# Second-layer attention values and sums in four column tiles, and two expert products of the next batch placed ahead of its one-hot

## The diff under test

1. `up0(0)` and `up0(1)` of the next step are split. Their products with `xt_b` (`up_ahead`) are issued in the step before: chunk 0 after the transposes of the next batch's `xn_a` and ahead of its queries and of the wait for the one-hot, chunk 1 behind the one-hot's transposes. The one-hot products stay in the next step. Since banks 2 and 3 are then occupied, logits and one-hot move to banks 5 and 7. The load of `w1` is waited for earlier.
2. C's product is turned round: weights are the value block or a 0/1 block `head_sum` (128 x 32), and the transposed probabilities stream, so that each head group writes 32 partitions of the bank. Values come out already transposed, and the sums come out repeated to the same shape. `out_t1` is gone on TensorE and on ScalarE; the reciprocal is of 128x128 instead of 128x16.
3. VectorE takes the statistics of the next batch's x (`norm_stats_a`) behind `xn_b` instead of ahead of it.
4. `out1(0)` goes ahead of A's output product, `down0(5)` ahead of `values1(2)`, and where no C runs, `down0(6)`, `down0(7)` and the bias product go ahead of the transposes of `xn_b`.

```diff
-VW = H0 * HD1 + H0
-PV, OT, OUT = slice(0, NG1 * VW), slice(144, 272), slice(272, 400)
+GW = P // NG1
+VAL, SUM, OUT = slice(0, P), slice(P, 2 * P), slice(2 * P, 3 * P)
...
+LOGITS0_BANK, OHT_BANK = 5, 7
...
-                nc.vector.tensor_copy(vblk1[:, :, :, H0 * HD1:VW], spread(spread(C["head4"], 1, NB), 2, NG1))
+                nc.vector.tensor_copy(head_sum[:].rearrange("p (h d) -> p h d", h=H0), spread(C["head4"], 2, HD1))
...
-                    pv = bank[tile_bank[j]][:, PV].rearrange("p (c v) -> p c v", c=NG1)
                     dve.wait_ge(sem["pv_psum1"], NJ * c + j + 1)
-                    link(nc.vector.reciprocal(inv1[:, j % 2].rearrange("p (c h) -> p c h", c=NG1),
-                                              pv[:, :, H0 * HD1:VW]), "C")
-                    tt(o1[:, j % 2].rearrange("p (c h d) -> p c h d", c=NG1, h=H0),
-                       pv[:, :, 0:H0 * HD1].rearrange("p c (h d) -> p c h d", h=H0),
-                       spread(inv1[:, j % 2].rearrange("p (c h) -> p c h", c=NG1), 3, HD1), ALU.mult).then_inc(
-                           sem["o_ready1"], 1)
+                    link(nc.vector.reciprocal(inv1[:, j % 2], bank[tile_bank[j]][:, SUM]), "C")
+                    tt(ot1[:, j % 2], bank[tile_bank[j]][:, VAL], inv1[:, j % 2], ALU.mult).then_inc(
+                        sem["ot_ready1"], 1)
...
                     norm_stats(SB, a, "B", 1.0, LN_EPS, xb[:, a % 2])
-                    if a + 1 < NB:
-                        norm_stats_a(a + 1)
...
                     norm_apply(SB, a, "B", xn_b, xb[:, a % 2])
+                    if a + 1 < NB:
+                        norm_stats_a(a + 1)
...
+                def up_ahead(i, k):
+
+                    mm(bank[2 + k][:], w1[:, k], xt_b[:, i % 2], True, False)
...
                     if k >= 2:
                         pe.wait_ge(sem["h_ready"], NC0 * b + k - 1)
-                    mm(bank[2 + k % 2][:], w1[:, k], xt_b[:, b % 2], True, False)
+                        mm(bank[2 + k % 2][:], w1[:, k], xt_b[:, b % 2], True, False)
                     mm(bank[2 + k % 2][:], flat(notsel[:, k * 4:(k + 1) * 4]), oht[:, b % 2], False, True).then_inc(
                         sem["h_psum"], 1)
...
                     for g in range(NG1):
-                        last = mm(bank[tile_bank[j]][:, g * VW:(g + 1) * VW], pt1[:, j % 2, cols(g)], vblk1[:, c, g])
+                        mm(bank[tile_bank[j]][g * GW:(g + 1) * GW, SUM], head_sum[:], pt1[:, j % 2, cols(g)])
+                    for g in range(NG1):
+                        last = mm(bank[tile_bank[j]][g * GW:(g + 1) * GW, VAL], vblk1[:, c, g], pt1[:, j % 2, cols(g)])
                     last.then_inc(sem["pv_psum1"], 1)
-
-                def out_t1(j):
-                    if CC:
-                        pe.wait_ge(sem["o_ready1"], NJ * c + j + 1)
-                        nc.tensor.transpose(bank[tile_bank[j]][:, OT], o1[:, j % 2], ident).then_inc(sem["ot_psum1"], 1)
...
+                if not CC:
+                    down0(6)
+                    yt_products()
                 if A:
                     pe.wait_ge(sem["xn_ready_B"], a + 1)
                     transposes(bank[0], flat(xn_b[:]), NJ, "xt_psum_B")
-                down0(6)
+                if CC:
+                    down0(6)
                 out1(2)
-                out_t1(3)
...
                     if a + 1 < NB:
+                        norm_t0(a + 1)
+                    if first:
+                        pe.wait_ge(sem["w1_loaded"], 16)
+                    up_ahead(a, 0)
+                    if a + 1 < NB:
                         queries0(a + 1)
                     pe.wait_ge(sem["onehot_ready0"], a + 1)
-                    oht_psum = bank[2][:, OHT].bitcast(BF16)
+                    oht_psum = bank[OHT_BANK][:, OHT].bitcast(BF16)
                     for j in range(NJ):
                         last = nc.tensor.transpose(oht_psum[:, cols(j)], flat(oh0[:, j]), ident_b[:])
                     last.then_inc(sem["oht_psum"], 1)
+                    up_ahead(a, 1)
```

More of the change, by code:

```diff
@@ L136, in build @@
         kblk1 = sb("kblk1", [P, NB, H1, KEYS])
-        vblk1 = sb("vblk1", [P, NB, NG1, VW])
+        vblk1 = sb("vblk1", [P, NB, NG1, GW])
+        head_sum = sb("head_sum", [P, GW])
         mask_f = sb("mask_f", [1, P])
@@ L176, in build @@
         q1 = sb("q1", [P, SEQ])
-        max1, inv1 = (sb(n, [P, 2, H1]) for n in ("max1", "inv1"))
+        max1 = sb("max1", [P, 2, H1])
+        inv1 = sb("inv1", [P, 2, P])
         sh1, ex1 = (sb(n, [P, 2, SEQ]) for n in ("sh1", "ex1"))
@@ L182, in build @@
         pt1 = sb("pt1", [P, 2, SEQ])
-        o1, ot1 = (sb(n, [P, 2, P]) for n in ("o1", "ot1"))
+        ot1 = sb("ot1", [P, 2, P])
         eq1, cd1 = (sb(n, [P, NJ, E1]) for n in ("eq1", "cd1"))
@@ L314, in prepare_values1 @@
                     last = nc.gpsimd.tensor_tensor(
-                        vblk1[:, b, :, 0:H0 * HD1].rearrange("p c (h d) -> p c h d", h=H0),
+                        vblk1[:, b].rearrange("p c (h d) -> p c h d", h=H0),
                         val1[:, b].rearrange("p (c h d) -> p c h d", c=NG1, h=H0),
@@ L443, in probs_t1 @@
                         evacuate(pt1[:, j % 2], bank[tile_bank[j]][:], "pt_psum1", NJ * c + j + 1, "pt_ready1")
-                def out_t1(j):
-                    if CC:
-                        evacuate(ot1[:, j % 2], bank[tile_bank[j]][:, OT], "ot_psum1", NJ * c + j + 1, "ot_ready1")
                 spare(0)
@@ L481, in step @@
                     evacuate(pt0[:], bank[0][:], "pt_psum0", a + 1, "pt_ready0")
-                out_t1(0)
                 probs_t1(2)
@@ L485, in step @@
                 spare(5)
-                out_t1(1)
                 probs_t1(3)
@@ L489, in step @@
                 spare(6)
-                out_t1(2)
                 spare(7)
@@ L499, in step @@
                         evacuate(SA["xt"][:], bank[0][:], "xt_psum_A", a + 2, "xt_ready_A")
-                    evacuate(oht[:, a % 2], bank[2][:, OHT].bitcast(BF16), "oht_psum", a + 1, "oht_ready")
+                    evacuate(oht[:, a % 2], bank[OHT_BANK][:, OHT].bitcast(BF16), "oht_psum", a + 1, "oht_ready")
             pipeline(step)
@@ L726, in argmax0 @@
                     dve.wait_ge(sem["logits_psum0"], a + 1)
-                    link(tt(lg0[:], bank[2][:, LOGITS0].rearrange("p (j e) -> p j e", j=NJ),
+                    link(tt(lg0[:], bank[LOGITS0_BANK][:, LOGITS0].rearrange("p (j e) -> p j e", j=NJ),
                             spread(A1["route0_b"], 1, NJ), ALU.add), "B")
@@ L926, in wait_prepared @@
             def wait_prepared():
-                pe.wait_ge(sem["w1_loaded"], 16)
                 pe.wait_ge(sem["w2_loaded"], 16)
@@ L980, in spare, with norm_t0, queries0 @@
                             tile(i, i % RING, i // RING, i + 1 < SLOTS)
-                def queries0(i):
+                def norm_t0(i):
                     pe.wait_ge(sem["xn_ready_A"], i + 1)
                     transposes(bank[0], flat(xn_a[:]), NJ, "xt_psum_A")
+                def queries0(i):
                     pe.wait_ge(sem["xt_ready_A"], i + 1)
                     mm(bank[0][:], w0s[:, 0:P], SA["xt"][:]).then_inc(sem["q0_psum"], 1)
+                def up_ahead(i, k):
+                    mm(bank[2 + k][:], w1[:, k], xt_b[:, i % 2], True, False)
                 def up0(k):
@@ L1008, in down0, with yt_products @@
                     mm(bank[4][:], w2[:, k], ht[:, k], k == 0, False)
+                def yt_products():
+                    if B:
+                        down0(7)
+                        mm(bank[4][:], b2_split[:], oht[:, b % 2], False, True).then_inc(sem["yt_psum"], 1)
                 def scores1(j):
@@ L1059, in step @@
                 if first:
+                    norm_t0(0)
                     queries0(0)
@@ L1126, in step @@
                 up0(6)
+                out1(0)
                 if A:
@@ L1133, in step @@
                     last.then_inc(sem["out_psum0"], 1)
-                out1(0)
-                out_t1(1)
+                down0(5)
                 values1(2)
-                down0(5)
                 probs_t1(3)
@@ L1161, in step @@
                     for j in range(NJ):
-                        last = mm(bank[2][:, LOGITS0][:, j * E0:(j + 1) * E0], xt_b[:, a % 2, cols(j)], A1["route0"])
+                        last = mm(bank[LOGITS0_BANK][:, LOGITS0][:, j * E0:(j + 1) * E0], xt_b[:, a % 2, cols(j)], A1["route0"])
                     last.then_inc(sem["logits_psum0"], 1)
```

## The computation

```python
# A, then B, then C, then D
x = x + _L0_xattn_ref(_layernorm(x), ctx_1024, mask, ...)   # 4 heads of 32
x = x + _L0_ffn_ref(_layernorm(x), ...)                     # 32 experts of width 32, one per token
x = x + _L1_xattn_ref(_layernorm(x), ctx_1024, ctx_1024, ...)  # 16 heads of 8
x = x + _L1_ffn_ref(_layernorm(x), ...)                     # 8 experts of width 512, one per token

# B
routed_idx = jnp.argmax(x_flat @ router_w.T + router_b, axis=-1)
h = jax.nn.relu(x_flat @ w1 + b1); y = jax.nn.relu(h @ w2 + b2)      # per expert
out_flat = y_all[routed_idx, jnp.arange(n)]

# C
scores = jnp.einsum('bhqd,bhkd->bhqk', qh, kh) / jnp.sqrt(jnp.float32(d_k))
attn = jax.nn.softmax(scores, axis=-1)
out = jnp.einsum('bhqk,bhkd->bhqd', attn, vh)
return out.transpose(0, 2, 1, 3).reshape(B, S, H * d) @ w_o.T + b_o
```

## The kernel as it stood

| what | before |
|---|---|
| median of 3 runs (lowest to highest) | 274.71 us (274.08 to 276.95) |
| the profiled execution's own time | 273.9 us |
| its span | 272.0 us |
| mean granted TensorE clock | 0.973 |
| TensorE matmul busy | 230.9 us (85%) |
| VectorE busy | 162.4 us (60%) |
| ScalarE busy | 111.5 us (41%) |
| GpSimd busy | 89.6 us (33%) |
| chain that ended last | PE 62%, DVE 24%, ACT 5%, issue 3% |

### Profiler output for the unedited kernel

How to read it: one execution, slowest core, us unless ns; L and a number is a source line. 1 busy time by engine, 2 the same in 40 slices (tenths; PEclk the granted TensorE clock), 3 DMA queues, 4 the chain that set the end, 5 groups by cost and what they waited for, 6 DMA issues and landing times.

```text
span 272.0 us, 4346 instructions
## 1 busy us (share of the span) xinstructions
PE 230.9 (85%) x1316; PEld 159.8 (59%) x1316; DVE 162.4 (60%) x560; ACT 111.5 (41%) x210; POOL 89.6 (33%) x103
## 2 busy tenths in 40 slices
PE   7668789957999977998969988779999699999970
PEld 2345435443457653556634555556888698899960
DVE  3898722368274979285684556484866576455440
ACT  1110122323355323336314254345665346677630
POOL 4175301133110206110625032062362566444441
PEclk9999999999999999999988999999999869999996
DMA  6996999999999980000110001343010013232200
GB/s 226 411 430 235 247 238 242 263 234 255 232 230 270 255 206 29 0 2 0 39 40 0 2 33 44 98 120 91 30 61 19 15 62 98 59 89 80 77 13 0
DMA packets 26742, 34.51 MB, mean 127 GB/s; under 512 B 1857, under 2 KB 24517, under 8 KB 26466
## 3 DMA queue, kind: packets, MB, share of 16 engines
q1 hardware_dynamic: 24274, 25.55, 38.5%
q10 hardware_dynamic: 720, 5.55, 4.9%
q0 software_dynamic: 1728, 3.16, 3.5%
HBM read 12.01 MB, written 23.15 MB: 129 GB/s over the span
## 4 chain that ended last, share of the span: by engine, by line
PE 62%; DVE 24%; ACT 5%; issue 3%; DMA 1%; ACTq 1%; POOL 1%; SPq 0%; DVEq 0%; POOLq 0%
PE bank L879 55%; PE bank L889 5%; DVE sh L532 2%; DVE max L535 1%; DVE xn_c L628 1%; DMA x_a<-x_in 1%; DVE st_A L617 1%; DVE xn_d L628 1%; DVE oh L532 1%; DVE st_B L617 1%; PE bank L943 1%; ACT pt L397 1%; DVE x_b L532 1%; DVE xn_b L628 1%; ACT ex L438 1%
## 5 line engine op out<-in xcount | busy, mean ns | idle before, releaser
L325 POOL DMA_INDIRECT out<-x_a x30 | 29.4, 979 | 39.0 <-DVE x_a L639 37.7
L879 PE MATMUL bank<-xt_b,w 128*128 128x512 f32 x64 | 34.6, 624 | 2.8 <-ACT oht L397 2.8
L879 PE MATMUL bank<-ht,w 128*128 128x512 f32 x64 | 33.2, 603 | 0.0
L397 ACT ACTIVATE ht<-bank,pk 128x512 f32<-128x512 f32 x32 | 21.9, 683 | 20.5 <-PE bank L879 20.4
L535 DVE TENSOR_REDUCE max<-bank 128x16 f32<-128x512 f32 x20 | 13.6, 682 | 21.9 <-PE bank L879 21.8
L377 POOL DMA_INDIRECT sorted_tokens<-row,pos x16 | 15.7, 984 | 16.9 <-DVE pos L653 12.4
L438 ACT ACTIVATE ex<-sh 128x512 f32<-128x512 f32 x16 | 10.1, 630 | 26.8 <-DVE sh L532 26.7
L879 PEld LDWEIGHTS bank<-vblk,pt 128*128 128x128 f32 x128 | 16.0, 193 | 3.3 <-ACT pt L397 1.9
L397 ACT ACTIVATE pt<-bank 128x512 f32<-128x512 f32 x20 | 11.8, 591 | 13.2 <-PE bank L889 13.2
L879 PE MATMUL bank<-vblk,pt 128*128 128x36 f32 x128 | 15.9, 270 | 1.4 <-ACT pt L397 1.4
L879 PEld LDWEIGHTS bank<-xt_b,w 128*128 128x128 f32 x64 | 11.0, 195 | 10.1 <-issue 7.4
(11 more groups left out here) (207 smaller groups left out, 502.7 us busy)
## 6 DMA issues: line engine op xcount, KB each, us to landing
sorted_tokens<-empty_row SPq DMA_DIRECT2D x16, 1156.5 KB, 17.6
slot_in<-sorted_tokens SPq DMA_DIRECT2D x30, 128.5 KB, 2.1
fc<-fc_in ACTq DMA_DIRECT2D x1, 2048.0 KB, 10.0
proj<-proj_in ACTq DMA_DIRECT2D x1, 2048.0 KB, 14.4
w<-w_in ACTq DMA_DIRECT2D x2, 512.0 KB, 5.0
x_a<-x_in SPq DMA_DIRECT2D x1, 768.0 KB, 6.9
cst<-consts SPq DMA_DIRECT2D x1, 695.0 KB, 5.7
pk<-pack SPq DMA_DIRECT2D x1, 577.0 KB, 4.5
```

What stands on the lines that cost most here:

```text
L325: nc.gpsimd.indirect_dma_start(out=out_rows, out_offset=bass.IndirectOffsetOnAxis(ap=down[:, r, D:].bitcast(U32), axis=0), in_=down[:, r, ...
L397: nc.scalar.activation(dst, src, func, **kw).then_inc(sem[ready], 1)
L879: return nc.tensor.matmul(dst, lhsT, rhs, start=start, stop=stop)
```

## Timing with the edit

The kernel now needs 1.3% less time.

| what | before | after |
|---|---|---|
| median of 4 runs each (lowest to highest) | 274.95 us (274.08 to 276.95) | 271.0 us (270.5 to 272.14) |
| profiled execution, its span | 273.9, 272.0 us | 271.22, 269.4 us |
| mean granted TensorE clock | 0.973 | 0.963 |
| TensorE busy | 230.9 us | 228.4 us |
| VectorE busy | 162.4 us | 172.3 us |

The ratio after to before is 0.9873, 95% interval 0.9825 to 0.9922: faster by 1.3%, 4 us in the medians. TensorE gave up only 2.5 us of busy time, at a mean clock that was lower by 0.01; VectorE took on 9.9.

The account below looks back on a forecast made before the run. TensorE was taken to bound the steps' middles (62% of the chain), VectorE's chain their borders. Gains 3.5 + 1.5 + 2.5 = 7.5 us, less some 1.5 for VectorE collisions, gave 6 us: 268.7 us, range 263 to 275.5.

Parts of the forecast that it names:

- the products themselves: Second attention: eight passes, 1.08 us, become sixteen of 128 columns; with part overlap taken as 1.1 us, so zero gain.
- The side-by-side bound of the forecast: Second attention: sixteen passes would take 0.53 us if four ran side by side, 2.1 us one after another.
- the larger reciprocals: Second attention, on VectorE: the larger reciprocals were claimed to cost little; no size was given.
- the transposes and the waits for `o`: Second attention: sixteen transposes (1.05 us over eight passes) and waits for `o` (2.1 us) go: 4 us, 2.5 on the path.
- filling the border: Steps' borders: two expert products ahead fill nearly all of 7.9 us of TensorE idling, less 0.8 at the start; counted 3.5 us.
- the wait for `xn_b`: Where only B runs beside A: last down products fill this wait, 2.8 us at longest; with statistics off its path, 1.5 us.
- collisions: On VectorE: some 1.5 us taken off the summed gain of 7.5 us, leaving 6 us.
- The mechanism named against it: Steps with C and D: VectorE's chain from the logits stays as long, so filling returns as a longer wait for `xn_c`.
- the statistics of the next batch: Where only B runs beside A: statistics off the path of `xn_b`, counted within the 1.5 us for that wait.
- The way to the other side: Second attention: column tiles run one after another, 16 us more against 7 gained, about 282 us; slower by over 1%: 0.13.

Follow-up runs that it names:

- the attention part alone: The kernel before with only change 2 (values and sums in four column tiles, wide reciprocal, no transpose of `o`); second timing 272.75 us against 275.43, ratio 0.9883.
- the border part alone: The kernel after with change 2 undone and changes 1, 3 and 4 kept; 274.65 us against 275.56 for the kernel before, ratio 0.997.

## Review

### Why the prediction was right, and what in it was wrong

Forecast were 268.7 us, 6 us less; 271.0 was measured, 4 less. The main cause of the gain is the second attention's product in four column tiles: sixteen passes occupy TensorE for 0.58 us, up to the start of the next product, where eight had mostly occupied it for 0.81, and no transpose and ScalarE copy stand behind the division. With this part alone the kernel took 272.75 us against 275.43, and forced into one column tile the same passes spanned 1.94 us in place of 0.64 and the kernel took 285.8. Where "at one clock" stands below, a straight line through 52 executions of all kernels has taken out the part of the granted clock, 1.65 us for each hundredth of its mean; by it the whole change gave 4.5 us.

- Forecast that the products themselves cost as much as before, 1.1 us a tile, and so give nothing: this step failed. They spanned 0.64 us, where fourteen of the sixteen tiles had spanned 0.98 and two 1.08; up to the next product's start it was 0.58 where it had been 0.81. That is 5.6 us less of TensorE over sixteen tiles by the spans, 3.7 by the starts. The side-by-side bound of the forecast, 0.53, was nearly met. The page "TensorE: Matmul & The Clock Gate" of the Trainium skill, section "Packing small matmuls — row/col tiling", gives 2.38 times for three column tiles. Its rule that column tiles run at the same time agrees with these runs, which show 3.0 times for four (1.94 against 0.64 us).
- Forecast that "the larger reciprocals cost VectorE little": this step failed too, the other way. One went from 0.255 to 0.951 us, 11.1 us in all. Cut to 16 columns, they gave the kernel 2.4 us back (at one clock, standard error 0.5). With the attention part alone the steps with A and C gained nothing, step 2 37.1 us against 36.4 and step 3 39.7 against 39.9, while step 4, without A, fell from 33.2 to 31.6. In step 2 one longer reciprocal, 0.7 us, stands ahead of `xn_b`, for which TensorE came to wait 1.9 us; why the rest of the gain was lost there no run shows.
- Forecast that the transposes and the waits for `o` give 2.5 us on the path: the waits for `o`, 2.1 us, are gone and so are the sixteen transposes, which had occupied TensorE for about 1.9 us, but how much of the time they gave apart from the shorter products no run separates. The attention part as a whole gave 2.7 us in the medians, 4.0 at one clock (standard error 0.35), against 2.5 forecast for it.
- Forecast that filling the border gives 3.5 us, and the wait for `xn_b` 1.5: this term was sized wrong, at 5 us, or 3.5 with the whole of the 1.5 taken off for collisions; the border part alone gave 0.9 us in the medians (274.65 against 275.56, no change by its interval) and 1.0 at one clock (standard error 0.3). The mechanism named against it, that VectorE's chain takes the filled time back, is what happened, and more strongly: 6.2 us of waits went and 6.1 new ones came, for the first ReLU (2.5), `xn_a` (1.5), `xn_c` (1.3 more) and `qcos` (0.8 more). In the step with all four blocks VectorE alone is the chain for 8.6 us from `x_c` on, before and after; that step took 39.9 us before and 40.1 with the border part alone.
- Forecast that the statistics of the next batch, off the path to `xn_b`, help it: true in the step with C beside A (34.9 us behind, 37.1 ahead), but in the first two steps the wait for GpSimd's `rstd_A`, 1.12 us each, landed ahead of the argmax, and `xn_b` came only 0.2 us sooner in the first, since VectorE then waited 1.13 us for GpSimd's `rstd_B`. With the statistics put back ahead, the kernel took 269.98 us, 0.4 us less at one clock with a standard error of 0.5: net about nothing.
- The way to the other side, column tiles one after another, had its size right: 282 us forecast, 285.8 measured when it was forced.

So the direction came out right, and that the total lay only 2 us off was partly luck. A border that gave 4 us less than its 5, and reciprocals taken for free, were made up for by products that the forecast had put at nothing and that gave up 3.7 to 5.6 us of TensorE's time. The parts nearly add up: at one clock -4.0 and -1.0 alone, -4.5 together.

### What to carry to other kernels

Products with 32 result rows each are worth turning round so that they lie in different column tiles: side by side they ran in a third of the time that the same passes took in one column tile, and so in less time than before even with twice as many passes. But look at what the new form asks of the next engine: summing into 128 repeated columns turned a cheap inverse of 16 numbers into one of 128 at 6.2 ns a column. Filling an idle stretch of one engine only pays if the chain on the other engine behind it gets shorter as well; find that chain first, and count the new waits against those removed.

### What the runs showed of the hardware

- The time follows the granted clock from run to run: the kernel before took 273.31 us at a mean clock of 0.979 and 277.12 at 0.961, the attention part alone 269.03 at 0.975 and 272.65 at 0.960. Differences of 1% between kernels need many runs, or the clock beside each.
- In the kernel after the clock fell to its lower level (0.50, 1.2 GHz) from 62 to about 65.4 us, and the four transposes of `xn_a` took 1.11 us there and 0.66 in the step before. In the 2.5 us ahead of the fall TensorE had waited 0.50 and 0.69 us, and it was busy for 0.32 us of the microsecond from 60. The kernel before had idled 2.77 us in one piece at the same place without a drop there. Why the clock fell in the one and not in the other no run here shows. The kernel before with the attention part alone, which changes nothing in that step, since no second attention runs in it, ran it at a mean of 0.93 in one profile and at 1.00 in another.
- The way back from column tiles to full products showed no gap: the transposes that follow the sixteen passes start at 127.65 us, before the last pass's modelled end at 127.71.
